# A decoder block with routed experts: tile table in two parts, expert number fetched earlier, last additions on DVE, attention norms applied by ACT

## The chip, the core and the metric

The kernel runs on one NeuronCore of one Trainium2 chip. The metric is the device time of one execution in microseconds. TensorE (PE) multiplies; VectorE (DVE), ScalarE (ACT) and GpSimd (POOL) do the rest; SyncE (SP) issues most DMAs. Each engine works through its own list of instructions in order, and the lists meet at semaphores.

## The reference

Input x has 8 batches of 256 tokens of width 128. Three steps follow, each `x = layernorm(x + f(x))` with no gain or offset.

```
attn:   q,k,v = low-rank projections per head (8 heads of 16), softmax over 256 keys, attn @ v
xattn:  16 heads of 8, keys and values from ctx (64 rows a batch, masked), then @ Wo + bo
ffn:    shared = (silu(x@sw1) * (x@sw3)) @ sw2
        logits = x @ router_w.T + bias; the 2 largest of 8 experts, softmax over the two
        moe = sum over the two of weight * ((silu(x@w1[e]) * (x@w3[e])) @ w2[e])
        f(x) = moe + shared
layernorm(x) = (x - mean) / sqrt(var + 1e-5)
```

## The kernel before

**Attention.** For every batch b a chain of steps is spread over the engines: project, max_unit, take_max, split_max, turn_max, score_unit, exp1, values, keep_o1, heads1 for self-attention; norm1 (DVE: division, addition, statistics), rstd1 (POOL: variance plus epsilon, then power -0.5, L690 to L692), apply1 (DVE, two instructions at L1046: subtract the mean, multiply by rs), turn_x1, and the same again with the suffix 2 for cross-attention. apply1 writes x1; residual1 (POOL) adds a bias row to it; apply2 writes the tokens x2 into acc, and turn_x2, keep_x2T and low_part make them ready for the experts. In what order the steps of different batches follow one another is written out by hand for each engine, as one long list of calls (PE at the end of its block, and likewise ACT, DVE, POOL). An engine that waits in one step does nothing of the next.

**Routing.** For each batch: router (PE), route (DVE: the two largest), rank (PE: counting with matmuls), place_rows (DVE: a row number for every token and expert), then scatter (POOL: four indirect DMAs that put the tokens and their weights into the DRAM buffer xs, which has a region for each expert, and was filled with blanks before). When all eight batches are placed, the DVE computes in `tables` (L1124 to L1145, 12 steps) how many tiles of 128 rows each expert has, and for each of the TILES = 39 tiles the expert's number (etab) and the first row (rtab).

**Tiles of the feed-forward part.** Tiles n = 0 to 15 are the shared expert on the tokens in place; n = 16 to 54 are the routed tiles j = n - 16. A tile goes through up (PE, three matmuls of 512 columns, L587, as an fp32 product split in high and low parts), silu (ACT L881), make_hid (DVE L1155), turn_hid (PE L596), keep_hidT (DVE L1160), down (PE L614), and then accumulate (DVE L1167) for shared tiles, or keep_y (ACT L888, times the weight) and send (POOL L742, an indirect DMA to ys) for routed ones. A routed tile is first loaded from xs (SP, L293 to L299, a ring of 12), turned (PE L566) and split by high (ACT L782) and low_rows (DVE L1149). From n = FIRST = 14 on, each engine runs a loop; PE's is turn(n + 2), up(n), turn_hid(n - 1), down(n - 2). For n of 16 and more, up begins with a register load of etab:

```python
pe.wait_ge(s["tables"], TABLE)
expert[n] = pe.eng.value_load(etab[0:1, j:j + 1], min_val=0, max_val=E)
pe.wait_ge(s["xl_done"], j + 1)
```

SP issues no routed load before the table and all 32 scatters are done, and the blanks written.

**Tail.** After the last send has landed, SP and ACT load ys back, 2 x 4 DMAs of 256 KB. For each of four chunks of four token tiles: add_first (POOL L754), an addition and statistics on the DVE (norm3), rstd3 (POOL), shift3 (DVE L1186: minus mean times rs), apply3 (ACT L894, scale and bias from memory, one instruction a tile), and a store (SP).

Of the kernel before, what the change touches and what calls it, by code (L numbers as in the profile page):

```python
# [49 lines left out]
C_UP, C_BASE, C_THR, C_TRI, C_J, C_J128 = 670, 798, 806, 822, 886, 886 + TILES  # L50
# [3 lines left out]
def decoder_kernel(nc, t):  # L54
    ctx = ExitStack()
    with ctx:
# [3 lines left out]
        def pb(name, shape, dt=F32):  # L60
# [29 lines left out]
        neghalf = sb("neghalf", [P, TC])  # L90
# [19 lines left out]
        rs1 = sb("rs1", [P, RING, QT])  # L110
        x1 = sb("x1", [P, RING, QT, P])
# [18 lines left out]
        rs2 = sb("rs2", [P, RING, QT])  # L130
        acc = xres
# [27 lines left out]
        count = sb("count", [1, E])  # L159
        table = spare[0:1, QT * ROWW:]  # L160
        over = table[:, 0:E * 16].rearrange("p (e m) -> p e m", e=E)
        ntile = sb("ntile", [1, E])
        upto = table[:, E * 16:E * (16 + E)].rearrange("p (e f) -> p e f", e=E)
        last = sb("last", [1, E])
        jump = sb("jump", [1, E])
        past = table[:, 192:192 + TILES * E].rearrange("p (j e) -> p j e", e=E)
        hop = table[:, 512:512 + TILES * E].rearrange("p (j e) -> p j e", e=E)
# [12 lines left out]
        yin = probs1[:].rearrange("p q s h k -> p (q s h k)").rearrange("p (c k n d) -> p c k n d", c=CHUNKS, k=TOPK, n=TC)  # L180
        yout = xT[:].rearrange("p (c n d) -> p c n d", c=CHUNKS, n=TC)
        st3 = sb("st3", [P, 2, TC, 6])
        mv3 = sb("mv3", [P, 2, TC, 2])
        ve3 = sb("ve3", [P, 2, TC])
        rs3 = sb("rs3", [P, 2, TC])
        nb3 = sb("nb3", [P, 2, TC])
# [13 lines left out]
            ids_set blank_set gap_tanh rows_kept rank_ready placed tables scattered  # L200
            xt_ready xh_done xl_done up_ready silu_done hid_done ht_ready ht_kept down_ready acc_done y_kept
            y_added n3_stat n3_done rstd3 shift3 w_high w_split""".split()
        names += [f"zeroed{b}" for b in range(B + 1)] + [f"{c}{k}" for c in ("loaded_t", "sent") for k in range(XTILES)]
        names += [f"loaded_y{k}{c}" for k in range(TOPK) for c in range(CHUNKS)]
# [48 lines left out]


        @block.sync
        def _(sp):
# [46 lines left out]
            for c in range(CHUNKS):  # L303
                load(yin[:, c, 0], back[:, 0, TC * c:TC * c + TC, :], f"loaded_y0{c}")
            outv = t["out"].rearrange("(n p) d -> p n d", p=P)
            for c in range(CHUNKS):
                sp.wait_ge(s["n3_done"], TC * (c + 1))
                load(outv[:, TC * c:TC * c + TC, :], yout[:, c], "stored")
            sp.wait_ge(s["stored"], 16 * CHUNKS)
# [3 lines left out]
        def _(pe):  # L313
# [304 lines left out]
            context_keys(); project(0); project(1); max_unit(0, 0); project_v(0); project_v(1); max_unit(0, 1)  # L618
            context_values(0); context_values(1); max_unit(1, 0); turn_max(0); score_unit(0, 0); score_unit(0, 1)
            project(2); max_unit(1, 1); values(0); max_unit(2, 0); project_v(2); heads1(0); max_unit(2, 1)  # L620
            turn_max(1); score_unit(1, 0); turn_x1(0); turn_max(2); score_unit(1, 1); project_q2(0); project(3)
            max_unit(3, 0); values(1); max_unit(3, 1); heads1(1); project_v(3); score_unit(2, 0); score_unit(2, 1)
            project(4); turn_max(3); max_unit2(0); max_unit(4, 0); turn_x1(1); values(2); turn_max2(0)
            score_unit(3, 0); project_v(4); project_q2(1); heads1(2); score_unit(3, 1); project(5); max_unit(4, 1)
            values(3); score_unit2(0); project_v(5); turn_x1(2); turn_max(4); max_unit2(1); project_q2(2); values2(0)
            heads1(3); score_unit(4, 0); heads2(0); score_unit(4, 1); turn_max2(1); turn_att2(0); project(6)
            max_unit(5, 0); turn_x1(3); project_out(0); project_q2(3); max_unit(5, 1); values(4); project_v(6)
            score_unit2(1); turn_x2(0); heads1(4); max_unit2(2); turn_max(5); values2(1); router(0); score_unit(5, 0)
            heads2(1); score_unit(5, 1); turn_att2(1); turn_x1(4); max_unit2(3); project_out(1); project_q2(4)
            max_unit2(4); values(5); turn_max2(2); max_unit(6, 0); heads1(5); project(7); score_unit2(2); turn_max2(3)  # L630
            turn_max2(4); turn_x2(1); rank(0); max_unit(6, 1); turn_x1(5); router(1); project_q2(5); max_unit(7, 0)
            values2(2); rank(1); heads2(2); score_unit2(3); turn_max(6); turn_att2(2); max_unit(7, 1); project_out(2)
            values2(3); score_unit(6, 0); heads2(3); project_v(7); score_unit(6, 1); turn_att2(3); project_out(3)
            turn_max(7); max_unit2(5); values(6); turn_x2(2); score_unit(7, 0); turn_x2(3); router(2); heads1(6)
            score_unit(7, 1); rank(2); router(3); turn_max2(5); score_unit2(4); values(7); turn_x1(6); rank(3)
            project_q2(6); heads1(7); max_unit2(6); values2(4); heads2(4); score_unit2(5); turn_att2(4); turn_max2(6)
            project_out(4); turn_x1(7); project_q2(7); values2(5); max_unit2(7); heads2(5); turn_x2(4); score_unit2(6)
            turn_att2(5); router(4); turn_max2(7); values2(6); project_out(5); score_unit2(7); heads2(6); up(0)
            rank(4); turn_att2(6); up(1); project_out(6); turn_x2(5); turn_hid(0); turn_hid(1); up(2); up(3)
            values2(7); router(5); down(0); down(1); heads2(7); turn_hid(2); turn_hid(3); rank(5); turn_att2(7); up(4)  # L640
            up(5); project_out(7); turn_x2(6); down(2); down(3); turn_hid(4); up(6); router(6); turn_hid(5); down(4)
            up(7); rank(6); down(5); turn_hid(6); up(8); down(6); turn_x2(7); turn_hid(7); up(9); router(7); down(7)
            turn_hid(8); up(10); rank(7); turn_hid(9); down(8); up(11); turn_hid(10); up(12); down(9); down(10)
            turn_hid(11); turn_hid(12); up(13); down(11)
# [11 lines left out]
        def _(pool):  # L656
# [32 lines left out]
            def rstd(name, b, mv, ve, rs):  # L689
                st = Steps(pool, name, 2 * b)  # L690
                st.then(g.tensor_scalar(ve, mv[:, :, 1], EPS, None, ALU.add))  # L691
                st.inc(g.tensor_tensor(rs, ve, neghalf[:, 0:ve.shape[1]], ALU.pow))  # L692

            def rstd1(b):
                pool.wait_ge(s["n1_stat"], NORM_STATS * (b + 1))
                pool.wait_ge(s["n1_done"], NORM_APPLY * (b - RING + 1))
                rstd("rstd1", b, mv1[:, b % RING], ve1[:, b % RING], rs1[:, b % RING])
# [8 lines left out]
            def rstd2(b):  # L706
                pool.wait_ge(s["n2_stat"], NORM_STATS * (b + 1))
                pool.wait_ge(s["n2_done"], NORM_APPLY * (b - RING + 1))
                rstd("rstd2", b, mv2[:, b % RING], ve2[:, b % RING], rs2[:, b % RING])
# [18 lines left out]
            def scatter(b):  # L728
# [5 lines left out]
                for k in range(TOPK):  # L734
                    for qt in range(QT):
                        g.indirect_dma_start(xs[:, :], bass.IndirectOffsetOnAxis(row[:, b, k, qt:qt + 1], 0), xrow[:, b, k, qt, :], None)\  # L736
                            .then_inc(s["scattered"], 16)
# [21 lines left out]
            rstd1(0); split_expert(6); split_expert(7); residual1(0); split_expert(8); set_ids(); rstd1(1)  # L759
            residual1(1); rstd1(2); residual1(2); rstd1(3); residual1(3); rstd2(0); low_part(0); rstd1(4); take_gap(0)  # L760
# [532 lines left out]
```

## Time and profile before

| | us |
|---|---|
| median of 3 runs (lowest, highest) | 320.96 (320.43, 324.03) |
| the profiled execution | 322.61 |
| its span in the trace | 320.4 |
| PE busy | 243.0 |
| DVE busy | 195.1 |
| ACT busy | 145.9 |
| POOL busy | 128.7 |

Busy times overlap. The profile counts from the start of the span; PEclk or "clock" is the clock that was granted to TensorE, 1.00 being 2.4 GHz and 0.50 being 1.2 GHz. In rows of waits, "A <- B" says that A stood idle until B was done; "issue" is time for which the trace shows no cause.

### The profile page before, as it was taken

What the parts mean: (1) busy time and instruction counts of PE and PEld (TensorE: products, weight loads), DVE (VectorE), ACT (ScalarE), POOL (GpSimd) and SP (SyncE); (2) the same over time, 40 slices, a digit from 0 to 9 for tenths busy, and PEclk for the clock granted to TensorE, in tenths of its full rate; (3) what the DMA queues carried; (4) which work ended last, traced back from release to release, by engine and by line L of the source; (5) the groups of instructions that cost most, each with busy time, mean ns of one, the idle gap of its engine ahead of it and who ended that gap; (6) DMA issues with size and microseconds to landing.
All of it is one profiled execution on the core that took longest, in us unless ns stands there. A gap on an engine that the chain in (4) does not pass through costs nothing.

```text
span 320.4 us, 6692 instructions
## 1 busy us (share of the span) xinstructions
PE 243.0 (76%) x2252; PEld 161.8 (50%) x2252; DVE 195.1 (61%) x606; ACT 145.9 (46%) x321; POOL 128.7 (40%) x180
## 2 busy tenths in 40 slices
PE   0957857789899797888877899678999999995000
PEld 0634333545546453555444567466776777774000
DVE  3593862666668599777645478865545555452290
ACT  1305645546655625467454633302445455552044
POOL 5003652202122025634751267640355455556391
PEclk9995969999999999999999899959999999999555
DMA  7699999500000000100100011002223222200833
GB/s 184 166 290 303 339 308 305 109 2 1 2 2 2 1 2 18 44 10 2 45 25 2 0 36 34 33 33 61 66 67 82 70 77 58 74 31 15 207 89 98
DMA packets 28496, 26.39 MB, mean 82 GB/s; under 512 B 3482, under 2 KB 25247, under 8 KB 28336
## 3 DMA queue, kind: packets, MB, share of 16 engines
q1 hardware_dynamic: 24080, 20.69, 23.6%
q0 software_dynamic: 2272, 4.24, 4.1%
q10 hardware_dynamic: 2112, 1.05, 1.3%
q8 instruction: 19, 0.31, 0.4%
q14 instruction: 13, 0.11, 0.1%
HBM read 11.70 MB, written 14.72 MB: 82 GB/s over the span
## 4 chain that ended last, share of the span: by engine, by line
PE 51%; DVE 14%; POOL 11%; issue 9%; ACT 8%; DMA 4%; SPq 0%; ACTq 0%; POOLq 0%; DVEq 0%
PE ps_pair L587 12%; POOL xs L736 8%; PE ps_pair L614 6%; PE ps_pair L407 5%; DVE mx L998 4%; PE ps_misc L420 3%; ACT probs L815 3%; PE ps_pair L596 3%; PE ps_pair L381 3%; PE ps_pair L475 2%; PE ps_misc L511 2%; PE ps_pair L404 2%; PE ps_pair L496 2%; PE ps_misc L363 1%; PE ps_misc L566 1%
## 5 line engine op out<-in xcount | busy, mean ns | idle before, releaser
L742 POOL DMA_INDIRECT ys<-probs,xT x39 | 38.3, 983 | 44.9 <-ACT probs L888 39.4
L998 DVE TENSOR_REDUCE mx<-ps_pair 128x4 f32<-128x1024 f32 x32 | 38.0, 1214 | 19.2 <-PE ps_pair L381 19.0
L815 ACT ACTIVATE probs<-ps_pair 128x1024 f32<-128x1024 f32 x32 | 31.6, 1023 | 17.4 <-PE ps_pair L407 17.4
L736 POOL DMA_INDIRECT xs<-xrow,row x32 | 31.6, 988 | 17.5 <-issue 7.8
L614 PE MATMUL ps_pair<-w 128*128 (+1 forms) x220 | 34.7, 284 | 0.5 <-DVE xres L1167 0.3
L1149 DVE TENSOR_TENSOR x2Tl<-ps_misc,x2Th 128x128 fp32r<-128x128 f32 x39 | 11.4, 291 | 33.5 <-ACT x2Th L782 32.5
L614 PEld LDWEIGHTS ps_pair<-w 128*128 128x128 f32 x220 | 29.9, 197 | 1.7 <-DVE w L1160 0.8
L587 PE MATMUL ps_pair<-w13l,x2Th 128*128 (+1 forms) x55 | 27.2, 495 | 4.1 <-issue 3.3
L782 ACT ACTIVATE x2Th<-ps_misc 128x128 fp32r<-128x128 f32 (+1 forms) x47 | 13.9, 296 | 35.6 <-PE ps_pair L587 35.6
L881 ACT ACTIVATE w<-ps_pair 128x256 f32<-128x256 f32 x55 | 20.8, 379 | 16.1 <-PE ps_pair L587 16.1
L596 PE MATMUL ps_pair<-consts,w 128*128 128x128 f32 x110 | 21.8, 285 | 6.6 <-DVE w L1155 6.0
L1155 DVE TENSOR_TENSOR w<-w,ps_pair 128x256 f32<-128x256 f32 x55 | 22.5, 410 | 4.2 <-ACT w L881 4.2
L1015 DVE TENSOR_REDUCE mx<-ps_pair 128x16 f32<-128x1024 f32 x16 | 18.9, 1215 | 9.6 <-PE ps_pair L475 9.4
L1160 DVE COPY w<-ps_pair 128x256 f32<-128x256 f32 x55 | 22.8, 415 | 2.9 <-PE ps_pair L596 2.5
L691 POOL TENSOR_SCALAR ve<-mv 128x2 f32<-128x2 f32 (+1 forms) x20 | 4.8, 242 | 48.3 <-DVE mv L1042 47.2
L381 PE MATMUL ps_pair<-kbd,q 32*128 32x512 f32 x128 | 18.2, 638 | 7.6 <-ACT kbd L804 2.5
L407 PE MATMUL ps_pair<-q,kbd 32*128 32x256 f32 x256 | 22.5, 439 | 0.0
L587 PE MATMUL ps_pair<-w13h,x2Th 128*128 (+1 forms) x55 | 22.2, 403 | 0.0
L587 PE MATMUL ps_pair<-w13h,x2Tl 128*128 (+1 forms) x55 | 22.1, 401 | 0.0
L596 PEld LDWEIGHTS ps_pair<-consts,w 128*128 128x128 f32 x110 | 14.5, 145 | 14.5 <-DVE w L1155 8.6
L826 ACT ACTIVATE probs<-ps_pair 128x1024 f32<-128x1024 f32 x16 | 16.1, 1027 | 11.4 <-PE ps_pair L500 11.4
L404 PE MATMUL ps_pair<-mT,onesel 32*128 32x256 bf16 x128 | 10.3, 304 | 9.4 <-ACT probs L815 4.7
(150 smaller groups left out, 498.0 us busy)
## 6 DMA issues: line engine op xcount, KB each, us to landing
xs<-bd SPq DMA_DIRECT2D x8, 1040.0 KB, 15.1
xT<-xs SPq DMA_DIRECT2D x39, 65.0 KB, 1.8
xrow<-in_w SPq DMA_DIRECT2D x6, 256.0 KB, 5.4
w<-in_w SPq DMA_DIRECT2D x1, 1152.0 KB, 12.7
xT<-in_xT SPq DMA_DIRECT2D x8, 128.0 KB, 4.2
probs<-ys SPq DMA_DIRECT2D x4, 256.0 KB, 5.9
probs<-ys ACTq DMA_DIRECT2D x4, 256.0 KB, 6.3
out<-xT SPq DMA_DIRECT2D x4, 256.0 KB, 2.3
```

The source lines that it names most:

```text
L381: m = mm(bank[k], q1[slot(k), b % RING, qt * P:(qt + 1) * P], kbd[slot(k), b % RING].rearrange("p h t -> p (h t)"), start=True, stop=True, ...
L407: m = mm(bank[k][:, h * S:(h + 1) * S], kbd[slot(k), b % RING, h, kt * P:(kt + 1) * P], q1[slot(k), b % RING, :], start=False, stop=True, ...
L587: m = mm(out, x, w[:, e].rearrange("p a z h -> p (a z h)"), start=i == 0, stop=i == 2)
L596: m = tr(ps_pair[1][:, 512 * (n % 2) + c * P:512 * (n % 2) + (c + 1) * P], hid[:, n % 2, c * P:(c + 1) * P], ident)
L614: m = mm(ps_pair[2][:, 512 * (n % 2):512 * (n % 2) + P], hidT[:, n % 2, c * P:(c + 1) * P], w2[:, e, c].rearrange("p a d -> p (a d)"), sta ...
L736: g.indirect_dma_start(xs[:, :], bass.IndirectOffsetOnAxis(row[:, b, k, qt:qt + 1], 0), xrow[:, b, k, qt, :], None)\
L742: g.indirect_dma_start(ys[:, :], bass.IndirectOffsetOnAxis(xt[:, k, D:D + 1].bitcast(I32), 0), yt[:, k], None, bounds_check=TOPK * B * S - ...
L815: a_(probs1[:, kt, 2 * z:2 * z + 2].rearrange("p s h q -> p (s h q)"), ps_pair[place["sc", b, kt][z]][:], ACT.Exp, scale=SCALE1).then_inc( ...
L881: a_(sg[:, n % 2], ps_pair[0][:, 512 * (n % 2):512 * (n % 2) + HF], ACT.Silu).then_inc(s["silu_done"], 1)
L998: v.tensor_reduce(mx1[:, b % RING, qt, 2 * z:2 * z + 2].rearrange("p s h -> p (s h)"), ps_pair[place["mx", b, qt][z]][:].rearrange("p (h k ...
L1155: v.tensor_tensor(hid[:, n % 2], sg[:, n % 2], ps_pair[0][:, c:c + HF], ALU.mult).then_inc(s["hid_done"], 1)
L1160: v.tensor_copy(hidT[:, n % 2], ps_pair[1][:, 512 * (n % 2):512 * (n % 2) + HF]).then_inc(s["ht_kept"], 1)
```

## The change

- **The table in two parts.** After six batches (GROUP = 6) count_tiles(0), span_tiles(0), fill_tables(0) (14 steps) count only full tiles and fill the entries of the first EARLY = 17 tiles; the same with 1 (16 steps) fills the remaining 22 after the eighth batch. SP waits before tile 0 for the first table and the 24 scatters of the first six batches, and before tile 17 for the second, the other 8 scatters and the blanks.
- **The register load** moves out of up into fetch(n + 1), which PE's loop calls behind up(n), ahead of turn_hid(n - 1).
- **Norms 1 and 2** are applied on ACT with scale rs and bias nb; POOL computes nb = -mean times rs, two steps more (4 instead of 2).
- **The tail** has five chunks (4, 4, 4, 2, 2 tiles). Both additions are on the DVE; nb is computed on POOL; SP and ACT issue 5 loads each instead of 4, and SP 5 stores.
- **The orders** of all four engines up to tile 13 are written anew. rank(4), router(5), rank(5) and turn_x2(5) now stand ahead of up(0); the first table stands ahead of make_hid(0), the second in three pieces between make_hid(7) and keep_hidT(7). Two memsets on the DVE are new.

```diff
+GROUP = 6
+EARLY = TOPK * QT * GROUP - (E - 1)
+LATE = TILES - EARLY
+TABLE = (14, 16)
+CHUNKS = ((0, 4), (4, 4), (8, 4), (12, 2), (14, 2))
...
-            sp.wait_ge(s["tables"], TABLE)
-            sp.wait_ge(s["scattered"], 16 * TOPK * NT)
-            sp.wait_ge(s[f"zeroed{B}"], 16)
             for j in range(TILES):
                 k = j % XTILES
+                if j == 0:
+                    sp.wait_ge(s["tables"], TABLE[0])
+                    sp.wait_ge(s["scattered0"], 16 * TOPK * QT * GROUP)
+                if j == EARLY:
+                    sp.wait_ge(s["tables"], TABLE[0] + TABLE[1])
+                    sp.wait_ge(s["scattered1"], 16 * TOPK * QT * (B - GROUP))
+                    sp.wait_ge(s[f"zeroed{B}"], 16)
...
+            def fetch(n):
+                j = n - SHARED
+                pe.wait_ge(s["tables"], TABLE[0] + (TABLE[1] if j >= EARLY else 0))
+                expert[n] = pe.eng.value_load(etab[0:1, j:j + 1], min_val=0, max_val=E)
...
-                    pe.wait_ge(s["tables"], TABLE)
-                    expert[n] = pe.eng.value_load(etab[0:1, j:j + 1], min_val=0, max_val=E)
...
                 if n < SHARED + TILES:
                     up(n)
+                if SHARED <= n + 1 < SHARED + TILES:
+                    fetch(n + 1)
                 if n - 1 < SHARED + TILES:
                     turn_hid(n - 1)
...
+            def scale_norm(st, mv, ve, rs, nb):
+                st.inc(g.tensor_scalar(nb, mv[:, :, 0], -1.0, None, ALU.mult))
                 st.then(g.tensor_scalar(ve, mv[:, :, 1], EPS, None, ALU.add))
-                st.inc(g.tensor_tensor(rs, ve, neghalf[:, 0:ve.shape[1]], ALU.pow))
+                st.then(g.tensor_tensor(rs, ve, neghalf[:, 0:ve.shape[1]], ALU.pow))
+                st.inc(g.tensor_tensor(nb, nb, rs, ALU.mult))
...
+            def apply_norm(out, y, rs, nb, name):
+                for qt in range(QT):
+                    a_(out[:, qt, :], y[:, qt, :], ACT.Identity, bias=nb[:, qt:qt + 1], scale=rs[:, qt:qt + 1]).then_inc(s[name], 1)
...
+            def count_tiles(w):
+                dve.wait_ge(s["placed"], PLACE * (B if w else GROUP))
...
             def norm3(c):
+                i, n = CHUNKS[c]
+                for k in range(TOPK):
+                    dve.wait_ge(s[f"loaded_y{k}{c}"], 16)
...
+                for k in range(TOPK):
+                    st.then(v.tensor_tensor(tiles, tiles, yin[:, k, i:i + n], ALU.add))
...
+            take_max2(7, 1); place_rows(4); split_max2(7); route(5); place_rows(5); count_tiles(0); span_tiles(0)
+            fill_tables(0); norm2_read(6); make_hid(0); make_hid(1); keep_hidT(0); keep_hidT(1); norm2_read(7)
...
+            accumulate(3); route(7); accumulate(4); keep_hidT(5); make_hid(6); place_rows(7); make_hid(7)
+            count_tiles(1); make_hid(8); span_tiles(1); keep_hidT(6); fill_tables(1); keep_hidT(7); keep_hidT(8)
+            accumulate(5); accumulate(6); make_hid(9); make_hid(10); accumulate(7); accumulate(8); keep_hidT(9)
```

## Rows read from the trace of the kernel before

**Rows 1.** The page: chain that ended last, share of the span by engine.
```profile
PE 51%; DVE 14%; POOL 11%; issue 9%; ACT 8%; DMA 4%; SPq 0%; ACTq 0%; POOLq 0%; DVEq 0%
```
**Rows 2.** Busy time by stretch: length, busy us of each engine, clock, DMA share, GB/s.
```profile
115.00:180.00 65.00, 54.60 (x679) 32.70 (x672) 44.82 (x149) 34.57 (x64) 29.85 (x49) 0.97 0.06 18
...
205.80:217.30 11.50, 6.26 (x25) 5.53 (x26) 7.84 (x25) 1.24 (x4) 5.03 (x8) 0.70 0.11 35
```
**Rows 3.** Waits of PE, 50 to 115 us: total, times, longest.
```profile
PE ps_pair L404 <- ACT probs L815: 2.5, 3, 1.2
...
PE ps_pair L381 <- DVE mx L1015: 1.4, 1, 1.4
```
**Rows 4.** The line of the applies, L1046, to 205 us: duration, what it waited for.
```profile
L1046 DVE TENSOR_SCALAR x<-y,mv,rs x16: 333/344/465, 43.8 to 164.4; 128x128 f32<-128x128 f32 x16
...
  POOL rs L692: 6.5, 5
```
**Rows 5.** Groups by line: POOL's two steps of a norm (the first from the page).
```profile
L691 POOL TENSOR_SCALAR ve<-mv 128x2 f32<-128x2 f32 (+1 forms) x20 | 4.8, 242 | 48.3 <-DVE mv L1042 47.2
...
L692 POOL TENSOR_TENSOR rs<-ve,neghalf 128x2 f32<-128x2 f32 x13 | 9.3, 719 | 1.1
```
**Rows 6.** Timelines of DVE, PE and POOL in the hole: start, duration, instruction, idle before.
```profile
205.87 0.59 DVE L1131 TENSOR_TENSOR count<-carry,consts 1x8 f32<-1x8 f32 x1
...
209.68 0.18 DVE L1145 TENSOR_TENSOR rtab<-hops,consts 1x39 int32<-1x39 f32 x1
...
210.24 0.69 PE L596 MATMUL ps_pair<-consts,w 128*128 128x128 f32 x2 [4.45 <-DVE w L1155]
...
211.97 0.96 POOL L736 DMA_INDIRECT xs<-xrow,row  x1 [0.30 <-issue]
...
217.23 0.33 PE L566 MATMUL ps_misc<-consts,xT 128*128 128x128 f32 x1 [0.80 <-DMA xT<-xs]
```
**Rows 7.** Timeline of some routed tiles: ups (L587), turn_hid (L596) and one make_hid (L1155).
```profile
221.14 0.49 PE L587 MATMUL ps_pair<-w13l,x2Th 128*128 x1 [0.48 <-issue]
...
221.93 0.38 PE L596 MATMUL ps_pair<-consts,w 128*128 128x128 f32 x2
...
222.62 0.48 PE L587 MATMUL ps_pair<-w13l,x2Th 128*128 x1
...
255.42 0.49 PE L587 MATMUL ps_pair<-w13l,x2Th 128*128 x1 [0.23 <-issue]
...
257.31 0.41 DVE L1155 TENSOR_TENSOR w<-w,ps_pair 128x256 f32<-128x256 f32 x1
...
257.88 0.38 PE L596 MATMUL ps_pair<-consts,w 128*128 128x128 f32 x2
...
259.04 0.49 PE L587 MATMUL ps_pair<-w13l,x2Th 128*128 x1 [0.22 <-issue]
...
289.73 0.49 PE L587 MATMUL ps_pair<-w13l,x2Th 128*128 x1 [0.21 <-issue]
```
**Rows 8.** Timeline of the tail.
```profile
301.34 1.26 POOL L754 TENSOR_TENSOR xres<-xres,probs 128x512 f32<-128x512 f32 x1 [5.24 <-DMA probs<-ys]
302.63 0.69 DVE L1176 TENSOR_TENSOR xres<-xres,probs 128x512 f32<-128x512 f32 x1 [10.00 <-POOL xres L754]
...
303.36 0.87 DVE L1178 BATCH_NORM_STATS2 st<-xres 128x6 f32<-128x128 f32 x4
304.26 0.38 DVE L1181 BATCH_NORM_AGGREGATE mv<-st 128x2 f32<-128x6 f32 x4
...
306.47 1.23 DVE L1186 SCALAR_TENSOR_TENSOR nb<-mv,rs 128x4 f32<-128x4 f32 x1
...
312.91 3.22 ACT L894 ACTIVATE xT<-xres,nb,rs 128x128 f32<-128x128 f32 x8 [0.55 <-DVE nb L1186]
...
313.22 1.03 POOL L692 TENSOR_TENSOR rs<-ve,neghalf 128x4 f32<-128x4 f32 x1
314.28 0.16 DVE L1186 SCALAR_TENSOR_TENSOR nb<-mv,rs 128x4 f32<-128x4 f32 x1 [1.41 <-POOL rs L692]
```

More of the change, by code:

```diff
@@ L157, in decoder_kernel @@
         blank = spare[:, 0:QT * ROWW].rearrange("p (r d) -> p r d", r=QT)
-        count = sb("count", [1, E])
         table = spare[0:1, QT * ROWW:]
[L161 to L167, printed above, removed]
+        count = [sb(f"count{w}", [1, E]) for w in range(2)]
+        ntile = [sb(f"ntile{w}", [1, E]) for w in range(2)]
+        last = [sb(f"last{w}", [1, E]) for w in range(2)]
+        jump = [sb(f"jump{w}", [1, E]) for w in range(2)]
+        over = [table[:, 128 * w:128 * w + 128].rearrange("p (e m) -> p e m", e=E) for w in range(2)]
+        upto = [table[:, 256 + 64 * w:320 + 64 * w].rearrange("p (e f) -> p e f", e=E) for w in range(2)]
+        past = [table[:, 384 + E * w * EARLY:384 + E * (w * EARLY + n)].rearrange("p (j e) -> p j e", e=E)
+                for w, n in enumerate(SPANS)]
+        hop = [table[:, 704 + E * w * EARLY:704 + E * (w * EARLY + n)].rearrange("p (j e) -> p j e", e=E)
+               for w, n in enumerate(SPANS)]
+        taken = sb("taken", [1, E + 1])
+        used = sb("used", [1, E + 1])
+        skip = sb("skip", [1, 1])
+        left = sb("left", [1, E])
+        step = sb("step", [1, E])
         pasts = sb("pasts", [1, TILES])
@@ L622, in _ @@
[L622 to L641, printed above, removed]
@@ new lines, in _ @@
+            router(0); score_unit2(2); heads2(1); rank(0); max_unit(5, 0); turn_att2(1); values2(2); project_out(1)
+            max_unit(5, 1); heads2(2); turn_max(4); turn_att2(2); heads1(3); project_out(2); score_unit(4, 0)
+            turn_x2(1); router(1); project_v(5); score_unit(4, 1); rank(1); turn_x1(3); turn_max(5); project_q2(3)
+            values(4); turn_x2(2); score_unit(5, 0); project_v(6); heads1(4); router(2); score_unit(5, 1); project(6)
+            max_unit2(3); values(5); turn_x1(4); max_unit(6, 0); project_q2(4); project_v(7); turn_max2(3)
@@ new lines, in _ @@
+            max_unit2(4); project(7); heads1(5); score_unit2(3); rank(2); max_unit(6, 1); values2(3); turn_max2(4)
+            max_unit(7, 0); turn_x1(5); heads2(3); project_q2(5); score_unit2(4); turn_att2(3); turn_max(6)
+            max_unit(7, 1); project_out(3); values2(4); score_unit(6, 0); heads2(4); score_unit(6, 1); turn_att2(4)
+            turn_max(7); max_unit2(5); turn_x2(3); values(6); router(3); score_unit(7, 0); turn_max2(5); rank(3)
+            score_unit(7, 1); project_out(4); heads1(6); score_unit2(5); values(7); values2(5); heads1(7); heads2(5)
@@ new lines, in _ @@
+            turn_x1(6); turn_att2(5); project_q2(6); project_out(5); max_unit2(6); turn_x1(7); turn_x2(4)
+            project_q2(7); router(4); max_unit2(7); turn_max2(6); turn_x2(5); rank(4); score_unit2(6); router(5)
+            turn_max2(7); rank(5); values2(6); score_unit2(7); heads2(6); up(0); up(1); values2(7); turn_att2(6)
+            turn_hid(0); turn_hid(1); heads2(7); project_out(6); down(0); turn_att2(7); up(2); up(3); project_out(7)
+            down(1); turn_hid(2); turn_hid(3); up(4); turn_x2(6); up(5); router(6); down(2); down(3); turn_x2(7)
@@ L645, in _ @@
+            turn_hid(4); rank(6); turn_hid(5); router(7); down(4); up(6); up(7); rank(7); down(5); turn_hid(6); up(8)
+            turn_hid(7); up(9); down(6); turn_hid(8); up(10); down(7); down(8); turn_hid(9); turn_hid(10); up(11)
+            up(12); down(9); down(10); turn_hid(11); turn_hid(12); up(13); down(11)
             for n in range(FIRST, SHARED + TILES + 2):
@@ new lines, in apply3 @@
+                for k in range(i, i + n):
+                    a_(yout[:, k, :], acc[:, k, :], ACT.Identity, bias=nb3[:, k:k + 1], scale=rs3[:, k:k + 1]).then_inc(s["n3_done"], 1)
+            keep_qk(0); keep_qk(1); keep_mT(0); high_part(0); exp1(0, 0, 0); high_part(1); exp1(0, 0, 1)
+            exp1(0, 1, 0); high_part(2); exp1(0, 1, 1); keep_qk(2); high_part(3); high_part(4); keep_o1(0); keep_mT(1)
+            high_part(5); high_part(6); exp1(1, 0, 0); exp1(1, 0, 1); apply1(0); high_part(7); exp1(1, 1, 0)
@@ L1210, in _ @@
[L1210 to L1213 removed]
+                i, n = CHUNKS[c]
+                for k in range(TOPK):
+                    dve.wait_ge(s[f"loaded_y{k}{c}"], 16)
```

316 lines of the change are left out of this document (154 added, 162 removed).

## The prediction

> **What bounds the kernel now.** Four views, in this order. First the chain of waits by engine [rows 1]: TensorE carries half of it, the rest is spread over DVE, POOL, ACT and DMA. No single engine bounds the kernel, so a saving counts only where it shortens what TensorE waits for. Then the busy time by stage [rows 2]. The stages are attention mixed with norms, router and shared expert (to 205.8 us), a hole (205.8 to 217.3), the routed tiles (217.3 to 291) and a tail without TensorE. In the second half of attention (115 to 180 us) TensorE is busy 84%, DVE 69%, ACT 53%; in the hole TensorE works 6.3 of 11.5 us and its granted clock is 0.70, part at 1.2 and part at 2.4 GHz. Then TensorE's waits in attention [rows 3]: they are short, and the largest names ACT, with DVE behind it. Last the timelines of the hole, of a few routed tiles and of the tail [rows 6 to 8], where the chain can be followed.
>
> **Tile table in two parts (hole).** In the kernel before, TensorE stops for 4.45 us [rows 6] because the DVE writes the whole table from 205.87 to 209.86 and make_hid stands behind it. After that it has about 7 us of work left, at half clock. At 217.23 it waits another 0.80 us for the first gathered tile, which hangs on the last scatter (issued until 212.93). The change lets tiles 0 to 16 start from six of the eight batches: their table and scatters lie before up(0), so the 0.80 us and the whole chain scatter, landing, load, turn leave the path. Tiles 17 to 38 need the second table and the last scatters, but the 17th routed tile comes some 27 us after the first; that cover is wide.
> What stays is DVE time: the second table has 16 steps. With 0.15 to 0.3 us for a small step and 0.35 for one over 22 tiles (0.47 over 39), that is 4.4 us where 4.0 were, in pieces of about 1.8, 0.8 and 1.8 us with make_hid(8) and keep_hidT(6) between them. I follow TensorE's order beside it: up(9), down(6), turn_hid(8) and up(10), about 2.5 us of work, fit into the 6.4 us between make_hid(7) and accumulate(6). So 3.9 us of idle time remain, and the stall hardly shrinks (0.5 us). What is saved is the wait for the first tile: without it the remaining work (3.5 us at 2.4 GHz) ends at 205.8 + 3.9 + 3.5 = 213.3, 4.0 us earlier than 217.3. If the clock falls again as it does now in this hole, 3.4 of those 4.0 are lost. Bounds: 0.6 and 7.9 us (the second if the pieces of the table hide wholly: 4.0 + 3.9). I take **3.0**, nearer to the case with the clock up, since the idle time is cut in pieces. The first table (14 steps, some 3.5 us of DVE) stands just ahead of norm2_read(6) and make_hid(0); its cover is values2(6), values2(7) and score_unit2(7) on TensorE, and if that is gone it costs part of the same 3 us.
>
> **Register loaded at the up matmuls (routed tiles).** Ups start at 221.14 and, 38 tiles later, at 289.73 [rows 7]: 1.805 us a tile. TensorE's own work is 1.48 a tile, the distance of the ups at 221.14 and 222.62, where nothing waited. The rest is a loop: an up started at 255.42 has its hid at 257.31 + 0.41 = 257.72, that is 2.30 later, and the up two tiles on starts at 259.04, 1.32 after that hid; 2.30 + 1.32 = 3.62 for two tiles, 1.81 each. In those 1.32 us TensorE's queue issues turn_hid, down, turn and then loads the expert's number into a register, and only then the up; the trace writes "issue" ahead of it. The change puts that load behind the up of the tile before, ahead of the wait for the next hid. Then hid to up is the wake-up (257.72 to the turn_hid at 257.88, 0.16) and turn_hid, down and turn (from 221.93 to the up at 222.62, 0.69), 0.85 in all, and the loop is (2.30 + 0.85) / 2 = 1.58. Who is late next: the same loop, through ACT and DVE, and behind it TensorE's 1.48. POOL needs 0.98 + 0.30 for a send, so it does not bind. The load's own duration has no row; it is at most 1.32 with the dispatch of the others, and the queue now has to fit dispatch, load and the next wake-up into one period. At 222.62 the up begins at once behind its turn although the same 1.3 us of issuing lay behind turn_hid of the tile before, so the queue does run ahead of the array. I take 1.62: 38 x 0.185 = **7.0 us**. Bounds: 8.6 (1.58 a tile), and -4 if the load now holds back turn_hid (0.3 over 1.6, so 1.9 a tile).
>
> **Last additions on DVE (tail).** Now: first rows landed at 301.3, POOL adds 1.26, DVE adds 0.69 and takes statistics (0.87 + 0.38) [rows 8], ACT's last apply ends at 316.13. After: per chunk of four tiles the DVE does two additions and statistics, 0.7 + 0.7 + 0.87 + 0.38 = 2.7 with gaps; the two chunks of two tiles take 1.5 each. Three chunks and two half ones: 11.2 us, the last statistics at 312.5. Then POOL's four small steps (0.2 + 0.2 + 0.72 + 0.2 with waits: 1.4) and two applies at 0.40: 314.7, a gain of 1.4 and perhaps 0.2 at a store half as large: 1.6. But rows show DVE and POOL blocking one another: the DVE's nb took 1.23 while POOL added and 0.16 when POOL was quiet [rows 8]. The additions now stand beside POOL's small steps of the chunk before. Counting 0.25 a chunk on the DVE and 0.3 on POOL's last chain leaves **0.9 us**. If the power step (1.03) were ahead of an addition each time, four times, the tail would be 2.5 longer than before.
> The Trainium skill ("SBUF — State Buffer", Who interferes with whom) says that a DVE instruction with two SBUF inputs and a GpSimd instruction that reads SBUF lock each other out for a whole instruction, whoever comes first. By that rule the 2.5 us loss is possible and the 1.6 us gain is not; nb's 1.23 against 0.16 agrees with it.
>
> **Both norms applied by ACT (attention).** The DVE gives up 32 applies at about 0.30 us paced (0.34 each alone [rows 4]), 9.6 us, and the 6.5 us that it stood waiting for POOL's rs. ACT gets 32 at 0.40 [rows 8], 12.9 us, which over some 200 us lifts its busy share by 6 points, to some 60%. POOL gets two steps more for each norm (0.24 each [rows 5]), 32 x 0.24 = 7.7 us, over a share of 46% in that stretch. The way from mv to the applied norm grows from 0.24 + 0.72 + 0.6 to 0.24 x 3 + 0.72 + 0.8, by 0.7 us for each of 16 norms; most lie beside other batches. TensorE's largest wait names ACT (2.5 us) where the one on DVE is 1.4 [rows 3]; the relief is on the engine it waits for less. The four orders are rewritten too, so rows of before bound this only loosely: TensorE is idle 10.4 us in 115 to 180 [rows 2], of which half at best is the DVE's doing (+5); on the other side half of the added latency (16 x 0.7 / 2) reaching TensorE gives -5. I take **1.0**, the DVE relief just ahead.
>
> **Sum.** 3.0 + 7.0 + 0.9 + 1.0 = 11.9 us. The profiled execution took 322.61 us (span 320.4): 310.7. The median of the runs lies 1.65 below it, so 309.1 on that scale.
>
> **The rivals.**
> A, the register load is not what the loop waits for, or it costs as much in its new place: the period stays 1.80. For it: the load has no row. Against: the 1.32 us is the same in both parities of the loop although TensorE is busy differently. Time: 309.1 + 7.0 = 316.1.
> B, the load holds back turn_hid: 1.9 a tile, 309.1 + 11 = 320.
> C, the pieces of the table hide, the clock stays up and the freed DVE shortens attention: 4.9 more in the hole and 4 in attention, 300.
> D, the additions always lose to the power step: 312.5. The Trainium skill page just named allows it.
> E, slower than before: ACT stands in line for POOL. An apply stands in ACT's fixed order, and exponentials of other batches are queued behind it; scores, values and so TensorE wait for them. Each of 16 norms can hold ACT for POOL's chain (1.4) and its own pair (0.8), 35 us in all. The other three savings are 10.9, so it decides once more than 31% of the 35 us reaches TensorE. At half: 322.61 - 10.9 + 17.6 - 1.65 = 327.7. For it: DVE did stand 6.5 us at this place. Against: only 5 of its waits were long enough to count.
>
> **How the numbers follow.** Forecast 0.48, A 0.15, B 0.05, C 0.20, D 0.06, E 0.06. The predicted time is 309.1. The range reaches up past A to 318, and down to 300 at C; B, E and the outer part of C are left out. About 1% (3.2 us) is what can be told from no change: under 317.8 is faster. Faster: forecast, C, D and four fifths of A, 0.86; same: the rest of A and B, 0.08; slower 0.06.
>
> **What would show it.** Ups of routed tiles 1.55 to 1.65 apart, with no "issue" ahead of the first up matmul; if they stay 1.80 apart, A. The first gathered tile turned with no wait for DMA, and the hole shorter than 8 us; TensorE's waits in it on make_hid around the second table, 3 to 4 us. In the tail no POOL addition, the DVE from 301 to 313 less the shift, each addition at 0.7, or longer beside the power step (D). In attention up(0) about 1 us earlier; if later by more than 5, look at ACT's idle time ahead of the applies (E). The forecast is wrong above all if the loop of the routed tiles closes elsewhere than at the register load.

## The result

| | before | after |
|---|---|---|
| median of 10 runs (us) | 322.44 | 311.50 |
| lowest to highest | 320.08 to 324.03 | 309.41 to 313.07 |
| profiled execution | 322.61 | 312.18 |
| its span | 320.4 | 310.4 |

The ratio is 0.966 (95% interval 0.962 to 0.970): 3.4% faster, some 11 us, where 11.9 were forecast. Some later executions of the kernel before ran in a slower state at a lower granted clock; every time and ratio here is of the fast ones alone. The sum came out well; its terms did not all. The stages are cut at the first up matmul (w13l) of tiles 14 and 54, read from TensorE's timelines (first the kernel before, whose up(54) is the last row of [rows 7], then after):

```profile
217.31 0.48 PE L587 MATMUL ps_pair<-w13l,x2Th 128*128 128x512 f32 x1
```
```profile
215.40 0.48 PE L610 MATMUL ps_pair<-w13l,x2Th 128*128 128x512 f32 x1
...
278.23 0.48 PE L610 MATMUL ps_pair<-w13l,x2Th 128*128 x1
```

| stage (us) | before | after | moved | forecast |
|---|---|---|---|---|
| start to up(14) | 217.31 | 215.40 | -1.9 | -4.0 (hole 3.0, attention 1.0) |
| up(14) to up(54) | 72.42 | 62.83 | -9.6 | -7.0 |
| up(54) to the end | 30.67 | 32.17 | +1.5 | -0.9 |

Of the profile after, first the chain that ended last, by engine, answering to [rows 1]. TensorE is down from 51% to 34% of it, POOL up from 11% to 18%.

```profile
PE 34%; POOL 18%; DVE 16%; issue 15%; ACT 11%; DMA 3%; ACTq 0%; POOLq 0%; SPq 0%; DVEq 0%
```

Busy time by stretch, columns as in [rows 2]: the second half of attention, and the routed tiles.

```profile
115.00:180.00 65.00, 55.78 (x681) 33.88 (x673) 42.61 (x129) 39.80 (x75) 26.47 (x56) 0.97 0.04 12
...
215.40:278.50 63.10, 63.10 (x402) 49.85 (x401) 38.98 (x125) 35.00 (x115) 33.73 (x35) 1.00 0.23 63
```

In the stretch of attention ACT rose from 34.57 to 39.80 us and the DVE fell from 44.82 to 42.61, while TensorE's share hardly moved. Among the routed tiles TensorE's row is now full: 63.10 of 63.10 us. Its busy time says little here: between the ups at 221.14 and 289.73 of the kernel before, the row already read 65.01 of 68.59 us, and the same 38 tiles became 8.9 us shorter. The distance of the ups is the measure.

The start of the program up to the first up matmul, up(0), before and after:

```profile
0.00:180.04 180.04, 142.34 (x1649) 84.33 (x1649) 117.12 (x322) 89.48 (x155) 57.60 (x97) 0.95 0.34 96
```
```profile
0.00:186.03 186.03, 148.04 (x1664) 86.88 (x1665) 115.59 (x331) 101.74 (x187) 69.07 (x133) 0.94 0.34 95
```

up(0) came 6.0 us later, where the prediction had it about 1 us earlier. TensorE's idle time ahead of it is the same (37.7 and 38.0 us); what grew is its busy time, by 5.7.

TensorE's timeline around the second table, answering to [rows 6]. Three waits behind the DVE, 3.1 us together, stand where one of 4.45 stood, and no wait for a DMA follows.

```profile
203.40 0.71 PE L637 MATMUL ps_pair<-w 128*128 128x128 f32 x4 [0.64 <-DVE w L1203]
...
207.55 0.71 PE L637 MATMUL ps_pair<-w 128*128 128x128 f32 x4 [1.56 <-DVE w L1203]
...
210.07 1.13 PE L637 MATMUL ps_pair<-w 128*128 128x128 f32 x8 [0.89 <-DVE xres L1210]
```

Some routed tiles, answering to [rows 7]: ups (L610) and a make_hid (L1198). The up at 251.57 has its hid at 253.47 + 0.41 = 253.88, 2.31 later, as before; the up two tiles on starts 0.83 after that hid, where it was 1.32. Half of 3.14 is the period, 1.57.

```profile
251.57 0.48 PE L610 MATMUL ps_pair<-w13l,x2Th 128*128 x1
...
253.47 0.41 DVE L1198 TENSOR_TENSOR w<-w,ps_pair 128x256 f32<-128x256 f32 x1
...
254.71 0.48 PE L610 MATMUL ps_pair<-w13l,x2Th 128*128 x1
```

The tail, answering to [rows 8]: the last send (POOL L768), the DVE's two additions (L1220), POOL's four steps of the first chunk (L715 to L718), the DVE's last statistics (L1225), POOL's last two steps of the last chunk, and ACT's last two applies.

```profile
283.61 0.98 POOL L768 DMA_INDIRECT ys<-probs,xT  x1 [0.30 <-issue]
...
290.30 1.42 DVE L1220 TENSOR_TENSOR xres<-xres,probs 128x512 f32<-128x512 f32 x2 [9.17 <-DMA probs<-ys]
...
293.13 0.58 POOL L715 TENSOR_SCALAR bd<-bd 128x4 f32<-128x4 f32 x1 [8.54 <-DVE bd L1225]
293.79 0.65 POOL L716 TENSOR_SCALAR bd<-bd 128x4 f32<-128x4 f32 x1
...
294.52 1.04 POOL L717 TENSOR_TENSOR bd<-bd,neghalf 128x4 f32<-128x4 f32 x1
...
295.64 0.65 POOL L718 TENSOR_TENSOR bd<-bd 128x4 f32<-128x4 f32 x1
...
301.17 0.25 DVE L1225 BATCH_NORM_AGGREGATE bd<-bd 128x2 f32<-128x6 f32 x2
...
303.25 0.71 POOL L717 TENSOR_TENSOR bd<-bd,neghalf 128x2 f32<-128x2 f32 x1
304.04 0.20 POOL L718 TENSOR_TENSOR bd<-bd 128x2 f32<-128x2 f32 x1
304.27 0.88 ACT L929 ACTIVATE xT<-xres,bd 128x128 f32<-128x128 f32 x2 [0.82 <-POOL bd L718]
```

The last apply ends at 305.15, and the span only at 310.4. What fills the gap is in the rows of the line to which the program's closing instructions are put down: count, then duration in ns (least, median, most) and when it started. First the kernel before, then after.

```profile
L56 POOLq DRAIN  x1: 6967/6967/6967, 313.2 to 313.2; - x1
...
L56 SPq DRAIN  x1: 13/13/13, 318.6 to 318.6; - x1
```
```profile
L61 POOLq DRAIN  x1: 6130/6130/6130, 304.0 to 304.0; - x1
...
L61 SPq DRAIN  x1: 13/13/13, 307.2 to 307.2; - x1
```

SP's drain starts when the last store has landed (318.6 and 307.2). POOL's drain lasts until 320.2 and 310.1, 5.9 us behind the end of POOL's last step in both (314.25 and 304.24), and the span ends with it. The theory to be tested: POOL's last step, not the last store, sets the end. (A drain is an instruction that closes an engine's list.)

### The profile page after: what moved, and what is told of

It is laid out like the page before. It is cut to its first block, busy times and chain, and to the rows that moved or that the text cites. A ratio compares the mean times of both kernels' runs of the same rounds, so it can differ in the third digit from the quotient of the medians.

```text
span 310.4 us, 6756 instructions
## 1 busy us (share of the span) xinstructions
PE 239.1 (77%) x2252; PEld 158.3 (51%) x2252; DVE 189.0 (61%) x596; ACT 158.8 (51%) x353; POOL 134.1 (43%) x220
## 4 chain that ended last, share of the span: by engine, by line
PE 34%; POOL 18%; DVE 16%; issue 15%; ACT 11%; DMA 3%; ACTq 0%; POOLq 0%; SPq 0%; DVEq 0%
POOL ys L768 10%; ACT probs L833 4%; DVE mx L1035 4%; PE ps_pair L427 4%; PE ps_misc L440 3%; PE ps_pair L495 3%; POOL xs L762 3%; PE ps_pair L516 3%; PE ps_pair L401 2%; ACT probs L844 2%; PE ps_pair L610 2%; PE ps_pair L490 2%; PE ps_pair L637 2%; PE ps_pair L424 1%; POOL bd L717 1%
## 5 line engine op out<-in xcount | busy, mean ns | idle before, releaser
L768 POOL DMA_INDIRECT ys<-probs,xT x39 | 38.3, 982 | 32.8 <-issue 21.0
L637 PEld LDWEIGHTS ps_pair<-w 128*128 128x128 f32 x220 | 28.7, 190 | 4.7 <-DVE w L1203 4.0
L610 PE MATMUL ps_pair<-w13l,x2Th 128*128 (+1 forms) x55 | 25.9, 471 | 0.0
L1198 DVE TENSOR_TENSOR w<-w,ps_pair 128x256 f32<-128x256 f32 x55 | 22.5, 411 | 3.8 <-ACT w L915 3.7
L401 PE MATMUL ps_pair<-kbd,q 32*128 32x512 f32 x128 | 19.2, 669 | 4.2 <-ACT probs L844 2.4
L610 PE MATMUL ps_pair<-w13h,x2Th 128*128 (+1 forms) x55 | 21.9, 397 | 0.0
L610 PE MATMUL ps_pair<-w13h,x2Tl 128*128 (+1 forms) x55 | 21.7, 394 | 0.0
L427 PE MATMUL ps_pair<-q,kbd 32*128 32x256 f32 x256 | 21.5, 424 | 0.0
L715 POOL TENSOR_SCALAR nb<-mv 128x2 f32<-128x2 f32 x16 | 3.8, 237 | 40.1 <-DVE mv L1079 39.6
L619 PEld LDWEIGHTS ps_pair<-consts,w 128*128 128x128 f32 x110 | 12.0, 141 | 13.7 <-DVE w L1198 13.0
L922 ACT ACTIVATE probs<-ps_pair,xT 128x128 f32<-128x128 f32 x39 | 14.3, 368 | 7.4 <-PE ps_pair L637 6.1
```

What stands on the lines that cost most here:

```text
L401: m = mm(bank[k], q1[slot(k), b % RING, qt * P:(qt + 1) * P], kbd[slot(k), b % RING].rearrange("p h t -> p (h t)"), start=True, stop=True, ...
L427: m = mm(bank[k][:, h * S:(h + 1) * S], kbd[slot(k), b % RING, h, kt * P:(kt + 1) * P], q1[slot(k), b % RING, :], start=False, stop=True, ...
L610: m = mm(out, x, w[:, e].rearrange("p a z h -> p (a z h)"), start=i == 0, stop=i == 2)
L619: m = tr(ps_pair[1][:, 512 * (n % 2) + c * P:512 * (n % 2) + (c + 1) * P], hid[:, n % 2, c * P:(c + 1) * P], ident)
L637: m = mm(ps_pair[2][:, 512 * (n % 2):512 * (n % 2) + P], hidT[:, n % 2, c * P:(c + 1) * P], w2[:, e, c].rearrange("p a d -> p (a d)"), sta ...
L768: g.indirect_dma_start(ys[:, :], bass.IndirectOffsetOnAxis(xt[:, k, D:D + 1].bitcast(I32), 0), yt[:, k], None, bounds_check=TOPK * B * S - ...
```

## The experiments

All ratios are to the kernel before, on the same chip in the same rounds.

**The register load alone.** The kernel before, with fetch as in the change:

```diff
 def up(n): ...
-    pe.wait_ge(s["tables"], TABLE)
-    expert[n] = pe.eng.value_load(etab[0:1, j:j + 1], min_val=0, max_val=E)
 ...
     if n < SHARED + TILES:
         up(n)
+    if SHARED <= n + 1 < SHARED + TILES:
+        fetch(n + 1)
```

> The kernel before, with the register load alone moved behind the up of the tile before. Theory: the load stood in the loop that limits the routed tiles (before: 1.805 us a tile, after: 1.572). Then the ups of tiles 16 to 54 are 1.57 us apart here too, the stage is 8.9 us shorter, and the time falls by about 2.8%. Rival: the period fell because of the other edits (the loads of tiles that started earlier, a table in parts, ACT's and DVE's state when the loop begins); then the period stays 1.80 and the time does not change.

Measured: ratio 0.975 (0.969 to 0.981), 313.2 us against 322.0. Tiles 16 to 54 are 1.571 us apart, and up(14) comes at 217.59, 0.3 later than before, the tail takes 30.6 us as before: nothing else moved. This one edit is three quarters of the whole change by the ratios, 8.8 of 10.9 us by the medians.

**The early start undone.** In the changed kernel, SP waits for everything before tile 0:

```diff
 if j == 0:
     sp.wait_ge(s["tables"], TABLE[0])
     sp.wait_ge(s["scattered0"], 16 * TOPK * QT * GROUP)
+    sp.wait_ge(s["tables"], TABLE[0] + TABLE[1])
+    sp.wait_ge(s["scattered1"], 16 * TOPK * QT * (B - GROUP))
+    sp.wait_ge(s[f"zeroed{B}"], 16)
```

> The changed kernel, but SP issues no routed tile before both tables, all scatters and the blanks are done, as in the kernel before. In the changed kernel up(14) starts at 215.40 and the last scatter is issued until 213.5. Theory: what the first tiles gain by starting early is the way from the last scatter over its landing and the load (4.3 us in the kernel before, from 212.93 to 217.23) minus what TensorE had left to do; then up(14) comes at about 217.9, 2.5 us later, and the time grows by 2 to 3 us. Rival: TensorE is not ready any sooner, its waits for the DVE around the second table set the time; then no change.

Measured: 0.980 (0.975 to 0.985), 315.0 us, some 3.4 more than the changed kernel (not in the same rounds). TensorE's timeline of it shows up(13), the turn of the first routed tile, and the ups of tiles 15 and 16:

```profile
211.31 0.48 PE L613 MATMUL ps_pair<-w13l,x2Th 128*128 128x512 f32 x1
...
215.19 0.33 PE L594 MATMUL ps_misc<-consts,xT 128*128 128x128 f32 x1 [2.49 <-DMA xT<-xs]
...
217.18 0.78 PE L613 MATMUL ps_pair<-w13l,x2Th 128*128 128x512 f32 x1
219.83 0.48 PE L613 MATMUL ps_pair<-w13l,x2Th 128*128 x1
```

From up(13) to up(16) it takes 8.52 us, where the changed kernel takes 4.36 (214.15 to 218.51): 2.7 of it up to up(14), for the wait of 2.49, where the theory had 2.5, and the rest behind it, with the up of tile 15 at half clock (0.78 instead of 0.48; the granted clock of the whole stretch was 0.80). The early start is worth 4.2 us.

**Four chunks in the tail.**

```diff
-CHUNKS = ((0, 4), (4, 4), (8, 4), (12, 2), (14, 2))
+CHUNKS = ((0, 4), (4, 4), (8, 4), (12, 4))
```

> The changed kernel with four chunks of four token tiles in the tail instead of 4, 4, 4, 2, 2. In the changed kernel the last apply ends at 305.15 and the last store has landed at about 307.2, but the span ends at 310.4; POOL's closing drain ends 5.9 us after POOL's last step (304.24 to 310.14; in the kernel before 314.25 to 320.18). Theory: POOL's last step sets the end, at a distance of 5.9 us. One chain of four small steps less brings that last step from 304.2 to about 302.8, and the span gets 1.4 us shorter. Rival: the last store sets the end, and the larger last chunk costs what the shorter chain gives: within 0.3 us of the changed kernel, or longer.

Measured: 0.965 (0.960 to 0.970), 310.7 us. From up(54) to the end 31.3 us, 0.8 less than after's 32.2, although the last store landed later (SP's drain at 307.5). POOL's drain ends at 303.0 + 6.1 = 309.1. The times of the two kernels, 310.7 and 311.5, are too close to be told apart; it is these rows that go against the rival. The size is 0.8 and not 1.4: the last power step takes 1.04 instead of 0.71, and a small step that stood beside an addition 0.68 instead of 0.29.

**POOL taken out of the tail.** ACT computes the root, the DVE the reciprocal and nb:

```diff
 # ACT
+a_(spot[:, 0:1], epsb[:, 0:1], ACT.Sqrt, bias=epsb[:, 0:1])        # ahead of the wait for the sends
+def root3(c):
+    act.wait_ge(s["n3_stat"], n3_stats(c + 1))
+    a_(rs3[:, i:i + n], mv3[:, i:i + n, 1], ACT.Sqrt, bias=epsb[:, 0:1])
 # DVE, behind the additions of the next chunk
+def shift3(c):
+    dve.wait_ge(s["root3"], c + 1)
+    v.reciprocal(rs3[:, i:i + n], rs3[:, i:i + n])
+    v.scalar_tensor_tensor(nb3[:, i:i + n], mv3[:, i:i + n, 0], -1.0, rs3[:, i:i + n], ALU.mult, ALU.mult)
 # POOL
-for c in range(len(CHUNKS)):
-    finish3(c)
```

> The changed kernel without POOL in the tail: ACT takes the square root of variance plus epsilon (its function table is loaded while the last sends land), the DVE the reciprocal and nb, one chunk later; POOL does nothing after its last send. Theory (POOL's drain, 5.9 us behind its last step, sets the end): the drain is then done at about 290.5 and the end moves to the landing of the last store. The DVE's chain is 290.3 + 11.0 + 1.2 = 302.5, root, reciprocal, nb and two applies bring 304.2, the store 306.5: 3.9 us less than 310.4. Rival (the drain is a fixed wait that some other engine's work or the DMAs set): only the small steps that POOL and DVE blocked one another with go away, 0.5 to 1 us.

Measured: 0.955 (0.949 to 0.961), 306.8 us, 4.7 less than the changed kernel's 311.5 (not in the same rounds). From up(54) to the end 28.7 us instead of 32.2, so 3.5 are the tail's. Of these, 0.5 are stores that landed earlier (SP's drain 28.5 behind up(54), 29.0 in the changed kernel); the other 3.0 are what POOL's drain had added behind the last store. The closing rows of this kernel: POOL is through at 287.4, and SP's drain, at 303.7, is the last; the span is 303.9.

```profile
L61 POOLq DRAIN  x1: 7538/7538/7538, 279.9 to 279.9; - x1
...
L61 SPq DRAIN  x1: 13/13/13, 303.7 to 303.7; - x1
```

**One idle step of POOL put back**, in the kernel of the experiment before.

```diff
+pool.wait_ge(s["n3_stat"], n3_stats(len(CHUNKS)))
+g.memset(neghalf[:, 0:1], -0.5).then_inc(s["w_high"], 1)
```

> a_root with one step for POOL put back: a memset of one column when the statistics of the last chunk are done, which nothing waits for. In a_root POOL's drain was over at 287.4, and the time from the last up to the end was 28.7 us (32.2 in the changed kernel). Theory: the closing drain ends 5.9 us behind POOL's last step, whatever that step is; the step ends at about 300.2, the drain at 306.1, so that last up to end is 30.9 us and the time 2.2 us more than a_root's. Rival: the drain's length comes from the power steps or from blocking with the DVE; then one idle memset drains at once and the time is a_root's.

Measured: 308.45 us, ratio 0.962 (0.950 to 0.973); from up(54) to the end 31.2 us, 2.5 more than a_root (forecast 2.2). ACT and DVE did the same work, the last store landed 28.7 us behind up(54) instead of 28.5, and nothing reads what the memset writes. POOL's drain went with it, and ended at 306.3, just ahead of the span's 306.6:

```profile
L61 POOLq DRAIN  x1: 6015/6015/6015, 300.3 to 300.3; - x1
```

**The second table spread over the loop.** The same 16 steps, behind make_hid of tiles 14 to 24:

```diff
-count_tiles(1); make_hid(8); span_tiles(1); keep_hidT(6); fill_tables(1); keep_hidT(7); keep_hidT(8)
+make_hid(8); keep_hidT(6); keep_hidT(7); keep_hidT(8)
 ...
+for _ in range(2 if n < FIRST + 5 else 1):
+    next(late_table, None)
```

> The changed kernel with the second table written one or two steps a tile in the loop of tiles 14 to 24, behind make_hid, instead of in three pieces ahead of tile 9. Theory: TensorE's waits of 0.64, 1.56 and 0.89 us between 203 and 210 are the DVE's, for the second table; they go (3.1 us), and in the loop the DVE has 0.5 us a tile to spare, so up(14) comes 3 us earlier and the period stays at 1.57: 1% faster than the changed kernel. Rival: the DVE stands in the loop that sets the period, so 16 steps of about 0.25 us make the tiles 14 to 24 longer by as much; no change, or 1 us longer.

Measured: 309.2 us, ratio 0.960 (0.951 to 0.970), 2.3 less than the changed kernel, in other rounds; the changed kernel's 0.966 lies within the interval. The stage itself shows it: from up(9) to up(14) it takes 8.3 us (204.87 to 213.18) instead of 10.35 (205.05 to 215.40). The waits of 1.56 and 0.89 shrank to one of 0.30, the one of 0.64 stayed, and so 2.0 us came of the 3.1 forecast:

```profile
203.22 0.71 PE L637 MATMUL ps_pair<-w 128*128 128x128 f32 x4 [0.64 <-DVE w L1237]
...
206.12 0.71 PE L637 MATMUL ps_pair<-w 128*128 128x128 f32 x4 [0.30 <-DVE w L1237]
```

The period is still 1.572 from tile 16 on: the DVE had the room.

**The norms on ACT, alone, in the old orders.** scale_norm and the applies as in the change, each apply ahead of its first reader:

```diff
-keep_x1T(0); keep_mT(2)
+apply1(0); keep_x1T(0); keep_mT(2)
 ...
-keep_o1(4); keep_rows(0)
+keep_o1(4); apply2(0); keep_rows(0)
```

> The kernel before with the two attention norms applied by ACT (two more steps on POOL for each), each apply placed right ahead of its first reader in ACT's order; no other order is changed. Theory of the prediction: the DVE's relief and the load on ACT nearly cancel, within 2 us of the kernel before. Rival: ACT stands in line for POOL with exponentials behind it, and up(0) comes later: 4 us or more slower.

Measured: ratio 1.053 (1.041 to 1.065), 337.9 us against 321.2: 16.7 us slower. In the profiles the spans differ by 14.2 (334.6 and 320.4): up(0) starts at 191.35 instead of 180.04, up(14) at 231.93 instead of 217.31, 14.6 later. Who waited for the applies (L849), in us and times, together with what ACT itself waited for ahead of them:

```profile
L849 ACT ACTIVATE x<-y,nb,rs x16: 481/490/524, 45.4 to 177.1; 128x128 f32<-128x128 f32 x16
L849 ACT ACTIVATE xres<-y,nb,rs x16: 479/484/502, 99.9 to 214.1; 128x128 f32<-128x128 f32 x16
...
  POOL nb L700: 1.4, 1
...
  PEld ps_misc L449: 19.4, 12
  PE ps_misc L449: 13.5, 10
```

ACT hardly stood for POOL (1.4 us). TensorE stood for ACT's applies (13.5 us, ten times), where in the kernel before it stood 1.2 us, twice, for the DVE's. The chain of waits of this run shows why: other batches' exponentials, 1.02 us each, stand in ACT's line directly ahead of an apply, and TensorE's next turn behind it. One such place:

```profile
127.83 0.91 ACT probs L834
128.74 0.77 ACT x L849 x2
129.56 0.69 PE ps_misc L449 x2
```

**The norms on the DVE, in the new orders.** The opposite edit, each apply two calls behind its norm:

```diff
-norm1(0); take_max(2, 0, 1); keep_v(2); take_max(2, 1, 0)
+norm1(0); take_max(2, 0, 1); keep_v(2); apply1(0); take_max(2, 1, 0)
 ...
-exp1(1, 0, 1); apply1(0); high_part(7)        # ACT
+exp1(1, 0, 1); high_part(7)
```

> The changed kernel with its new orders, but the two attention norms applied by the DVE again (two instructions each, POOL's chain two steps as in the kernel before), each apply two calls behind its norm in the DVE's order. The opposite edit, ACT's applies in the old orders, cost 14 us (337.9 against 324.4). Theory 1, the orders carry the norms: new orders were written for ACT's applies, and a move back costs here too, 3 to 10 us. Theory 2, ACT is the worse engine for them whatever the order: 3 us or more faster than the changed kernel. Theory of the prediction, nearly neutral: within 2 us.

> The changed kernel itself, to stand beside a_dvenorm on one chip: 311.5 us as before, with the span's end 5.9 us behind POOL's last step and a period of 1.57 us for the routed tiles.

Measured in the same rounds: 320.6 us (0.996, 0.993 to 1.000) and, for the changed kernel, 311.8 (0.969, 0.961 to 0.978). So 8.8 us slower; up(14) comes at 223.91 instead of 215.01, 8.9 later, and everything behind it is the same. TensorE waited 6.0 us for the DVE's applies; in the changed kernel it waits 3.0 for ACT's. Ahead of up(0) TensorE stood idle 44.7 us instead of 37.7, so some 4 of these 7 are waits for something else than an apply. Each move was tried with one placement of the applies: either, made in orders that were written for the other engine, costs 9 to 15 us up to up(14). Whether the DVE's applies would do as well in orders of their own was not tried.

**All that helped, together.** a_root and a_spread, with chunks `((0, 2), (2, 4), (6, 4), (10, 4), (14, 2))`.

> a_root and a_spread together, with chunks of 2, 4, 4, 4, 2 tiles so that the DVE starts on a smaller first load. If the savings add up: 3.5 us of a_root's tail, 3.1 us of the second table, and about 1 us for the earlier first chunk, 303.5 us; if the DVE's steps in the loop cost what they save, 306.5.

Measured: ratio 0.948 (0.939 to 0.957), 304.9 us against 321.2 on that chip; span 301.2. It is faster than both kernels, by about 6.6 us than the changed one (not in the same rounds). From up(54) to the end 28.3 us, so the small first chunk brought 0.4 and not 1. From up(9) to up(14) it takes 8.3 us as in a_spread, so both savings are there together.

## Why the prediction was right, and where its terms were off

- **The register load** was the largest term and its mechanism held as written: the loop through the hid of the tile before is 2.31 + 0.83 where 2.30 + 0.85 was forecast. I took 1.62 between the loop's 1.58 and a margin for the queue; it measured 1.57, so no margin was needed. 38 tiles gave 8.9 us, not 7.0, and b_fetch shows that the load alone did it. Rivals A and B are out. The same loop still binds, as forecast: the ups come 1.66 and 1.48 apart by turns, 1.48 being TensorE's own pace, and the weight loads of turn_hid wait for make_hid's tile 39 times, 11.2 us in all.
- **The table in two parts.** That the stall for the DVE would mostly stay was right: 3.1 us of waits, forecast 3.9, before 4.45. The clock did stay up (1.00 from 186 us on), and the early start is worth 4.2 us (a_late), as the 4.0 of the good case had it. A small reading was off: of the "about 7 us of work" from 210.24 on, 0.80 is the wait for the first tile, so the work was 6.2. The stage from the start to up(14) gave 1.9 where 4.0 were forecast for both its terms, but one profile of each kernel doesn't settle that. a_late is the changed kernel, instruction for instruction, until SP's first routed load (193.48 in the changed kernel), and yet its up(0) came at 182.48 where the changed kernel's came at 186.03 and, profiled again, at 185.64. The granted clock up to up(0) goes with it: 0.97 in a_late and 0.94 in both others. Likewise up(14) came at 215.40, 215.17 and 215.01 in the changed kernel, a_four and after_again, but at 212.66 and 212.85 in a_root and a_root_late, whose edits lie behind it save for one small memset. Why the clock differed is open. A gain of 1.9 to 4.7 us is what these profiles show.
- **Attention.** This term was not borne out. Its sign was up(0) about 1 us earlier; it came 6.0 later, and with a_late's clock still 2.4. For that case the prediction says to look at ACT's idle time ahead of the applies: in the changed kernel it is 5.6 us, seven times for POOL's nb, but TensorE stood only 3.0 us, twice, for an apply, and no longer idle than before in all. So it isn't E. rank(4), router(5), rank(5) and turn_x2(5), some fifteen matmuls more, now stand ahead of up(0); what they take, what the clock took, and what the norms gave or cost are not parted by any run. Of the gain of 1.9 to 4.7 us up to up(14) the early start alone is 4.2, which leaves attention, shorter stall included, between 2.3 us lost and 0.5 won. What the prediction did not see is how much hangs on the orders: up to up(14), ACT's applies in the old orders cost 14.6 us and the DVE's in the new ones 8.9, while the change, with ACT's applies and new orders, is about level. It said that orders written anew are bounded only loosely, which was so; its -5 does not cover the move in the old ones. Rival E, for that kernel, named the price about rightly (half of 35 us, 17.6; measured 14.6 up to up(14)) and the mechanism in part: the exponentials that it saw beside the apply are what the rows show, but they stood ahead of it, and ACT did not stand in line for POOL.
- **The tail** is the step that failed. It was reckoned to the last apply and store. By that measure the additions on the DVE were about neutral (last send to last apply 21.0 before, 21.5 after), less good than the 0.9 forecast. The DVE did as forecast (11.1 us from 290.30 to 301.42, forecast 11.2). But the prediction let POOL's last chain begin there and end 1.4 later; POOL worked through its twenty steps from 293.13 to 304.24 without a wait and was done 2.8 behind. Four of its small steps took 0.58 to 0.68 beside an addition instead of 0.20 to 0.23, which is some 1.7 us; and the first rows landed 6.7 us behind the last send instead of 6.2. The forecast's own sum was wrong too: 1.6 less 0.25 for each of five chunks and 0.3 for POOL leaves 0.05, not 0.9. But the end is set by POOL's last step plus 5.9 us, and the change gave POOL four steps for each of five chunks. From the last send (start) to POOL's last step it takes 20.6 instead of 19.1, and the span's tail is 1.5 longer, the same number. Taking POOL out of the tail gave 3.5 us back, and one memset with no reader cost 2.5 again (a_root, a_root_late). It was visible before: the last store had landed at 318.6 and the span ended at 320.4, and nothing in the prediction asked what happened in between. Rival D, that the power step goes ahead of every addition, is not what the rows show: no addition waited for it for more than 0.1 us (pairs of additions took 1.42, 1.39 and 1.38). The Trainium skill ("SBUF — State Buffer", Who interferes with whom) has a DVE instruction with two SBUF inputs and a POOL instruction that reads SBUF block one another, the one issued first going ahead; the rows agree: each time the DVE's addition had begun first, and POOL's step took 0.65 beside it and 0.20 without.

That 3.4 came out near 3.7% is partly luck: 2.6 us more from the routed tiles, 2.4 less from the tail and about 2 less ahead of them.

## What to carry to other kernels

Where a loop is limited by a latency and not by an engine, write the loop down with its numbers and look for an instruction on it that doesn't need the value it waits behind; a register load on a sequencer's queue is such a one. Work moved to another engine has to be put into that engine's order anew: what it waits behind there can cost more than the work. Busy time can hide a latency: a row of TensorE that was 95% full held 8.9 us to be had. And look at what lies between the last store and the end of the span before shortening anything ahead of it.

## What the runs showed of the hardware

POOL's closing drain ended 5.9 us behind the end of its last step in every profile whose closing rows were read, whatever the step was: a power step (before, b_fetch), a multiplication (after), a memset of one column (a_root_late), the last indirect DMA (a_root: 280.58 + 0.98 = 281.56, drain until 287.4). The DVE's and ACT's drains ended 0.1 us or less behind their last instruction. Why POOL's takes so long was not tried. And the register load on TensorE's queue made up 0.49 us of the loop of two tiles where it stood behind the wait for the hid (hid to up 1.32, without it 0.83); ahead of that wait it cost nothing that the rows show, since 2.31 + 0.83 is the whole of the 3.14.
